# Another order of the last step and of the tail: exponentials, h2T of batch 6, v of batch 5

## The edit

In step 7, h2T of batch 6 goes to bank A instead of O[1], and so its transposes wait until ftok has been read out of A. ScalarE runs the four exponentials right behind the shift, and makes u of batch 6 behind them. The v of batch 5 leaves its place between the shift and PV and follows k of batch 6 in the tail; its gating on VectorE and its output add on GpSimd (POOL) move behind with it. On VectorE the mixing for k and the mixing for r are separate functions: the one for k of batch 6 runs between the two halves of PV's read-out, the one for r between the two normalizations of batch 7. In the tail the idle matmuls (keep_warm) are gone, TensorE has another order, and ScalarE does tanh of batch 6 between the two halves of u, and the last tanh behind both halves of the squared relu.

```diff
--- before.py
+++ after.py
@@ -186,7 +186,7 @@
 
 
         def h2T_bank(b):
-            return C if b < LAST - 1 else O[1]
+            return C if b < LAST - 1 else A
 
         def k_bank(b):
             return C if b < LAST - 1 else E[3]
@@ -318,9 +318,7 @@
                         pool.wait_ge(dve_xn0, 2)
                     at_least(pool, act_xn, t + 1)
                     rstd1_of(t + 2)
-                if t == LAST:
-                    gated_wv(LAST - 1)
-                if is_mixed(t - 2):
+                if is_mixed(t - 2) and t < LAST:
                     add_mix(t - 2)
                 if 0 < t + 1 < B:
 
@@ -329,6 +327,8 @@
                     pool.tensor_tensor(fT_lo[:], fT[:], fT_hi[:].bitcast(F32), ALU.subtract).then_inc(pool_fT_lo, 1)
                 if 0 <= t:
                     rstd2_of(t)
+            gated_wv(LAST - 1)
+            add_mix(LAST - 2)
             gated_wv(LAST)
             add_mix(LAST - 1)
 
@@ -402,15 +402,12 @@
                                    scale=before[:, m, b:b + 1], bias=modT[:, b, 2:3]).then_inc(act_u, 1)
 
             for t in STEPS:
-                if is_mixed(t - 2) and t < LAST:
+                if is_mixed(t - 2):
                     tanh(t - 2, slice(0, S), r_bank(t - 2)[:])
                 if t == 0:
 
                     act.wait_ge(pe_wT, 1)
                     act.copy(ffn_wT[:], C[:, 0:3 * P].rearrange("p (n d) -> p n d", n=3)).then_inc(act_wT, 1)
-                if t == LAST:
-                    tanh(t - 2, slice(0, S), r_bank(t - 2)[:])
-                    previous_token(t - 1, slice(0, S), h2T_bank(t - 1)[:], t - 1)
                 if 0 < t + 1 < B:
                     act.wait_ge(pe_xnT, t + 3)
                     act.wait_ge(pe_fT, t + 2)
@@ -422,7 +419,7 @@
                 if 0 <= t:
                     exp(t, 2)
                     exp(t, 3)
-                if is_mixed(t - 1) and t < LAST:
+                if is_mixed(t - 1):
                     if t == 1:
                         act.wait_ge(pool_mix, 6)
                     previous_token(t - 1, slice(0, S), h2T_bank(t - 1)[:], t - 1)
@@ -445,12 +442,12 @@
                         act.wait_ge(pool_sh2, 2 * t + h + 1)
                         normalize(xn2, t, blocks(h), rstd2, sh2, act_xn2)
 
-            for h in range(2):
-                if h == 0:
-                    tanh(LAST - 1, slice(0, S), r_bank(LAST - 1)[:])
-                previous_token(LAST, half(h), E[h][:, 0:H], LAST + h)
+            previous_token(LAST, half(0), E[0][:, 0:H], LAST)
+            tanh(LAST - 1, slice(0, S), r_bank(LAST - 1)[:])
+            previous_token(LAST, half(1), E[1][:, 0:H], LAST + 1)
             for h in range(2):
                 squared_relu(LAST + h, half(h), O[h][:, 0:H])
+            for h in range(2):
                 tanh(LAST + h, half(h), E[h][:, 0:H])
 
         @block.vector
@@ -503,7 +500,7 @@
                                             ALU.subtract, ALU.mult)
                 ins.then_inc(done, 1)
 
-            def mixed_tokens(n, b, cols, src):
+            def mixed_for_k(n, b, cols, src):
 
                 if n == 0:
                     dve.wait_ge(pool_mix, 6)
@@ -511,6 +508,9 @@
                 at_least(dve, pe_k, min(n, LAST))
                 dve.scalar_tensor_tensor(xkT[:, cols], src, now[:, 0, b:b + 1], u[:, b, 0, cols], ALU.mult,
                                          ALU.add).then_inc(dve_xk, 1)
+
+            def mixed_for_r(n, b, cols, src):
+
                 at_least(dve, pe_r, min(n, LAST))
                 dve.scalar_tensor_tensor(xrT[:, cols], src, now[:, 1, b:b + 1], u[:, b, 1, cols], ALU.mult,
                                          ALU.add).then_inc(dve_xr, 1)
@@ -603,12 +603,11 @@
                                       ALU.mult).then_inc(dve_nmx_row, 1)
                 if 1 < t + 2 < B:
                     stats1(t + 2)
-                if t == LAST:
-                    mixed_tokens(t - 1, t - 1, slice(0, S), h2T_bank(t - 1)[:])
-                if is_mixed(t - 2) and t + 2 >= B:
+                if is_mixed(t - 2) and t + 2 == LAST + 1:
                     gated_v(t - 2, slice(0, S), v_bank(t - 2)[:])
                 if is_mixed(t - 1) and t < LAST:
-                    mixed_tokens(t - 1, t - 1, slice(0, S), h2T_bank(t - 1)[:])
+                    mixed_for_k(t - 1, t - 1, slice(0, S), h2T_bank(t - 1)[:])
+                    mixed_for_r(t - 1, t - 1, slice(0, S), h2T_bank(t - 1)[:])
                 if 0 <= t:
                     at_least(dve, dve_x1, NT * t)
                     at_least(dve, pool_ve2, 4 * t)
@@ -625,11 +624,16 @@
                                                      ALU.mult, ALU.add).then_inc(dve_x1, 1)
                         dve.wait_ge(dve_x1, NT * t + 2 * h + 2)
                         stats(t, blocks(h), st2, mv2, dve_st2, dve_mv2, NT * t + 2 * h)
+                        if t == LAST and h == 0:
+                            mixed_for_k(LAST - 1, LAST - 1, slice(0, S), h2T_bank(LAST - 1)[:])
 
             normalize(xn2, LAST, 0, mv2, rstd2, pool_rstd2, 2 * LAST, dve_last_xn2)
+            mixed_for_r(LAST - 1, LAST - 1, slice(0, S), h2T_bank(LAST - 1)[:])
             normalize(xn2, LAST, 1, mv2, rstd2, pool_rstd2, 2 * LAST + 1, dve_last_xn2)
-            for h in range(2):
-                mixed_tokens(LAST + h, LAST, half(h), E[h][:, 0:H])
+            gated_v(LAST - 2, slice(0, S), v_bank(LAST - 2)[:])
+            for h in range(2):
+                mixed_for_k(LAST + h, LAST, half(h), E[h][:, 0:H])
+                mixed_for_r(LAST + h, LAST, half(h), E[h][:, 0:H])
             gated_v(LAST - 1, slice(0, S), v_bank(LAST - 1)[:])
             for h in range(2):
                 gated_v(LAST + h, half(h), O[h][:, 0:H])
@@ -693,7 +697,8 @@
 
             def k_of(b):
                 pe.wait_ge(dve_xk, b + 1)
-                pe.wait_ge(dve_xr, b + 1)
+                if b < LAST - 1:
+                    pe.wait_ge(dve_xr, b + 1)
                 pe.matmul(k_bank(b)[:], wkT, xkT[:], start=True, stop=True).then_inc(pe_k, 1)
 
             def v_of(b):
@@ -752,6 +757,7 @@
                     pe.wait_ge(dve_nmx, t + 1)
                     pe.transpose(O[0][:, 0:P].bitcast(F32R), nmx[:], ident_r[:]).then_inc(pe_nmx, 1)
                 if t == LAST:
+                    pe.wait_ge(dve_ftok, LAST + 1)
                     h2T_of(t - 1)
                 if is_mixed(t - 2) and t < LAST:
                     pe.wait_ge(act_tanh, t - 1)
@@ -763,9 +769,6 @@
                         rows = slice(32 * i, 32 * i + 2 * NT)
                         pe.matmul(E[i][:], ones_r[rows], nmx_row[rows].rearrange("p j s -> p (j s)"), start=False,
                                   stop=True, skip_group_check=True).then_inc(pe_shift, 1)
-                if t == LAST:
-                    pe.wait_ge(act_tanh, t - 1)
-                    v_of(t - 2)
                 if 0 < t + 1 < B:
                     pe.wait_ge(act_hT, t + 3)
                     pe.wait_ge(dve_ftok, t + 1)
@@ -777,8 +780,6 @@
                     pe.wait_ge(dve_ftok, t + 1)
 
                     for h in range(2):
-                        if t == LAST and h == 1:
-                            pe.wait_ge(dve_xr, LAST)
                         for k in range(NT):
                             if h == 0:
                                 pe.wait_ge(act_exp, NT * t + k + 1)
@@ -809,16 +810,15 @@
                 each_block(blocks(h), lambda j: O[h][:, blk(j % 2)], lambda j: kaT[:, blk(j)], wv_g[:], pe_v)
 
             k_of(LAST - 1)
+            pe.wait_ge(act_tanh, LAST - 1)
+            v_of(LAST - 2)
+            last_h2T(0)
             r_of(LAST - 1)
-            last_h2T(0)
+            last_h2T(1)
+            last_k(0)
             v_of(LAST - 1)
-            keep_warm(WARM[3])
-            last_h2T(1)
-            keep_warm(WARM[4])
-            last_k(0)
+            last_k(1)
             last_r(0)
-            keep_warm(WARM[5])
-            last_k(1)
             last_v(0)
             last_r(1)
             last_v(1)
```

## The program it belongs to

```python
mod = (silu(c) @ wmod).reshape(8, 6, 1, 128)          # sa, ca, ga, sb, cb, gb; |ga|, |gb| at least 0.25
h = layernorm(x) * (1 + ca) + sa
f = h @ W + b
e = f @ f.T + clip(|s - t|, 0, 10) * 0.01             # 512 x 512
x = x + ga * (softmax(e) @ f)
h = layernorm(x) * (1 + cb) + sb
hp = h shifted by one token (zeros ahead of the first)
r = sigmoid((mu_r * h + (1 - mu_r) * hp) @ W_r.T)
k = square(relu((mu_k * h + (1 - mu_k) * hp) @ W_k.T))
x = x + gb * (r * (k @ W_v.T))
```

## The kernel as it stood

| | |
|---|---|
| time, median of 3 runs | 124.11 us (123.38 to 124.25) |
| profiled execution, its own time | 122.97 us |
| its span | 121.2 us |
| busy: PE, PE weight loads | 110.5 us (91%), 88.7 us (73%) |
| busy: DVE, ACT, POOL | 89.6 us (74%), 84.3 us (70%), 56.9 us (47%) |
| granted TensorE clock, mean | 0.993 of full speed |
| chain that ended last, by engine | DVE 41%, PE 26%, ACT 17%, issue 10%, DMA 2%, POOL 2% |

### Profiler output for the unedited kernel

The page is one execution under the profiler, slowest core; times in us unless marked ns, Lnnn a source line. Parts: engine busy times, 40 slices in busy tenths (PEclk is TensorE's granted clock), DMA queues, the critical chain, the costliest instruction groups (busy, mean ns, idle before and its releaser), DMA issues.

```text
span 121.2 us, 2275 instructions
## 1 busy us (share of the span) xinstructions
PE 110.5 (91%) x694; PEld 88.7 (73%) x694; DVE 89.6 (74%) x328; ACT 84.3 (70%) x167; POOL 56.9 (47%) x128
## 2 busy tenths in 40 slices
PE   5989969987999999999999999999999997898980
PEld 4746739875967697959786878778787966696860
DVE  4877783895499929991999389956993499678691
ACT  4355669557986699569956997679776847734860
POOL 5513506723276096707681586238644075044240
PEclk9999999999999999999999999999999999999997
DMA  3860399000000003000300020001200300002006
GB/s 92 221 165 0 119 326 286 16 0 0 0 0 3 0 8 87 0 3 0 92 0 0 0 85 2 0 5 29 57 3 0 87 5 3 0 0 87 0 0 173
DMA packets 9963, 5.91 MB, mean 49 GB/s; under 512 B 848, under 2 KB 9696, under 8 KB 9952
## 3 DMA queue, kind: packets, MB, share of 16 engines
q1 hardware_dynamic: 9936, 5.78, 17.0%
q10 hardware_dynamic: 16, 0.00, 0.0%
HBM read 3.68 MB, written 2.11 MB: 48 GB/s over the span
## 4 chain that ended last, share of the span: by engine, by line
DVE 41%; PE 26%; ACT 17%; issue 10%; DMA 2%; POOL 2%; DVEq 0%; ACTq 0%; POOLq 0%
DVE scores L576 14%; ACT u L401 8%; ACT pT L356 7%; DVE xs L624 7%; PE pv L786 6%; DVE st L474 6%; PE bank_c L652 5%; DVE xrT L515 4%; PE scores L764 4%; DVE mx L576 2%; DMA xs<-in_L_attn_x_dram 2%; DVE nmx_row L601 2%; DVE mv L480 2%; PE scores L681 2%; DVE nmx L585 1%
## 5 line engine op out<-in xcount | busy, mean ns | idle before, releaser
L341 ACT ACTIVATE xn<-xs,sh,rstd 128x128 f32<-128x128 f32 x56 | 24.0, 507 | 10.4 <-POOL sh L263 10.4
L786 PE MATMUL pv<-ftok,pT 128*128 128x129 f32 x256 | 30.0, 276 | 0.1
L786 PEld LDWEIGHTS pv<-ftok,pT 128*128 128x128 f32 x256 | 29.3, 192 | 0.8 <-issue 0.8
L576 DVE CUSTOM_DVE_ANT_0 scores<-scores,bias 128x512 f32<-128x512 f32 x32 | 21.2, 721 | 0.8 <-PE scores L732 0.8
L356 ACT ACTIVATE pT<-scores 128x512 f32<-128x512 f32 x32 | 16.5, 604 | 7.2 <-PE scores L764 7.2
L261 POOL TENSOR_TENSOR rstd<-ve,neg_half 128x2 f32<-128x2 f32 (+1 forms) x21 | 16.9, 805 | 1.7
L258 POOL TENSOR_SCALAR ve<-mv 128x2 f32<-128x2 f32 (+1 forms) x21 | 4.0, 192 | 29.1 <-DVE mv L480 28.4
L512 DVE SCALAR_TENSOR_TENSOR xkT<-bank_c,now,u 128x512 f32<-128x512 f32 x6 | 4.5, 751 | 16.2 <-ACT u L401 16.2
L474 DVE BATCH_NORM_STATS2 st<-xs 128x6 f32<-128x128 f32 x64 | 14.8, 282 | 1.1 <-DMA xs<-in_L_attn_x_dram 0.6
L726 PE MATMUL scores<-fT_hi 128*128 128x512 f32 x32 | 15.4, 480 | 0.0
L329 POOL TENSOR_TENSOR fT_lo<-fT,fT_hi 128x512 fp32r<-128x512 f32 x7 | 8.9, 1268 | 7.9 <-ACT fT_hi L352 7.9
(11 more groups left out here) (111 smaller groups left out, 199.4 us busy)
## 6 DMA issues: line engine op xcount, KB each, us to landing
xs<-in_L_attn_x_dram SPq DMA_DIRECT2D x7, 256.0 KB, 5.8
out_dram<-ys SPq DMA_DIRECT2D x7, 256.0 KB, 2.3
gates<-gate_dram SPq DMA_DIRECT2D x1, 896.0 KB, 4.9
xs<-in_L_attn_x_dram SPq DMA_DIRECT2D x2, 128.0 KB, 2.2
wm<-in_L_wmod_dram SPq DMA_DIRECT2D x1, 256.0 KB, 3.0
out_dram<-ys SPq DMA_DIRECT2D x2, 128.0 KB, 2.3
wm<-in_L_wmod_dram SPq DMA_DIRECT2D x1, 128.0 KB, 2.6
wa<-in_L_attn_W_dram SPq DMA_DIRECT2D x1, 64.0 KB, 2.7
```

The source lines that it names most:

```text
L341: ins = act.activation(dst[:, j], xs[:, b, j], ACT.Identity, scale=rs[:, j:j + 1], bias=sh[:, j:j + 1])
L576: dve.tensor_tensor_reduce(E[i][:], E[i][:], bias[:, (NT - 1 - i) * P:(NT - 1 - i) * P + S], 1.0, LOWEST, ALU.add, ALU.max, mx[:, i:i + 1] ...
L786: mm = pe.matmul(O[h][:, j * (D + 1):(j + 1) * (D + 1)], pT[:, k, blk(2 * h + j)], ftok[:, k], start=(k == 0 and j == 0), stop=(k == NT - ...
```

## Expected

No single engine was taken as the limit, but a chain of exponentials, PV, VectorE's read-out and statistics of batch 7, and the tail's short halves. Terms 0.5 + 0.3 + 0.1 gave plus 0.9 us: 125.0 us, between 123.5 and 126.1.

## Measured

New time over old: 1.0097, so slower.

The changed kernel takes 124.87 us, median of 6 executions (124.27 to 125.22), against 123.69 us for the kernel before (6 executions, 123.38 to 124.25). The ratio is 1.0097, with a 95% interval of 1.0056 to 1.0139: about 1.2 us slower. Timed again later, the ratio was 1.0133 (1.0106 to 1.0160). The traced execution of the changed kernel took 124.27 us, with a span of 122.5 us (before: 122.97 us and 121.2 us).

A forecast was written before the change was run, and what follows sets the result against it.

The forecast's parts named there:

- The exponentials ahead of u: Head of step 7: without u of batch 6 ahead, exponentials start near 104.72 instead of 105.12, PV and first read-out follow, minus 0.4 us.
- The mixing for k between the halves of the read-out: VectorE: batch 6's 0.75 us mixing now splits the read-out; second reciprocal goes from 109.77 to about 110.1, plus 0.35 net.
- The mixing for r ahead of the second normalization: VectorE: 0.75 us of mixing goes where it waited only 0.60 us; normalization starts about 0.5 us later than 112.41.
- The gating of batch 5 ahead of the first half's mixing: VectorE's tail: 0.68 us of gating precedes a mixing that had some 0.4 us of idle time to give, plus 0.3.
- ScalarE's and TensorE's orders: Tail: square's wait, tanh delaying second u, and two groups of four transposed matmuls; plus 0.1 us together, overlapping VectorE's delay.
- The square's wait for v of batch 5: ScalarE's tail: the square of batch 6 must now wait for v of batch 5; counted within the plus 0.1 us.
- The strongest way to the other side: PV's second half ends late enough that mixing for k fits VectorE's wait; head's gain reaches the tail whole, 123.5 us.

## Review

### Why the prediction was right about the time, and where its steps missed

The prediction was 0.9 us slower, 125.0 us, counted from 124.11 us; measured were 1.2 us slower and 124.87 us, counted from 123.69. The direction came out right. That the size did too is in part luck: at full clock the traces show 0.70 us, less than forecast, and the rest (0.5 us here, 1.1 us on the other chip) has a cause that stands nowhere in the sum.

- **The exponentials ahead of u, minus 0.4 us.** Right: they start 0.58 us behind the shift instead of 0.99, and PV and the first read-out follow by 0.40 us each.
- **The mixing for k between the halves of the read-out, plus 0.35 net.** Mis-sized: the second reciprocal moved by 0.03 us against the shift. VectorE used to wait there for PV's second half: between the start of the aggregations (109.33 us) and the second reciprocal (109.77) lay 0.44 us, in the changed kernel 0.22 up to the mixing and 0.65 from its start to the reciprocal. So the mixing costs 0.43 us net instead of 0.75, and the head's 0.40 covers it. (It did not run under PV before, as the prediction says, but mostly ahead of it: from 105.26 to 106.01 us, with PV's start at 105.86.)
- **The mixing for r ahead of the second normalization, 0.5 us later.** Mis-sized: 0.03 us. With the stretch before it not delayed, the mixing fitted into VectorE's wait for GpSimd's 1/sqrt, 0.60 us in the kernel before.
- **The gating of batch 5 ahead of the first half's mixing, plus 0.3 us.** Right in size: the mixing of the first half starts 0.30 us later against the shift (9.56 instead of 9.26). But it does not add to the rest; the path to the end goes through the second half, where the delay has the cause of the next point.
- **ScalarE's and TensorE's orders, plus 0.1 us, since they overlap with VectorE's delay.** This is the step that failed: at full clock it is what the tail's loss consists of. They don't overlap, they chain. VectorE's mixing for r of batch 6 now ends at 113.09 us, TensorE's r of batch 6 starts behind it at 113.15, and the second half's transposes stand behind r, 0.29 us later than before against the shift (9.41 instead of 9.12). tanh of batch 6 needs r, and it overwrites the buffer that the gating of batch 5 reads, so it started only at 114.45, after 0.26 us in which ScalarE waited for that gating. The second half of u stands behind tanh, 0.68 us later than before against the shift, and the second k is later by the same 0.68. With tanh moved behind u, 0.38 us came back between the first reciprocal and the last add. With the new orders alone, in the kernel before, the time was unchanged (123.54 against 123.44 us). So it is the orders together with the later r and gating that cost; the later r and gating alone were not measured. The new order of the last halves (the last tanh behind both squared relus, r of the first half behind the second k) added another 0.26 us up to the last add, the difference between 0.68 and 0.94, and all but 0.02 of it came back between the last add and the end, which is 0.24 us shorter. That makes the tail's 0.70 us. The square's wait for v of batch 5, which the prediction counts here, cost nothing, and neither did the four matmuls of it that TensorE now has in the tail (four, where the prediction counts two groups of four): with v of batch 5 back ahead of PV the square started 0.31 us earlier against the shift, and the last add no earlier (15.01 us behind it, 15.00 in the changed kernel).
- **Not in the prediction: TensorE's clock.** Moving v of batch 5 away from between the shift and PV left TensorE there without work for 0.7 to 0.8 us, while it waited for the first exponential. Neither trace of the changed kernel itself has a fall. Two traces of close variants have one, the first with another order of ScalarE 9 us later, the second with two idle matmuls some 3 us ahead of PV: the granted clock is 1.00 up to PV and then 0.50 (1.2 instead of 2.4 GHz) for some 3 us, PV took 5.45 us instead of 3.88, and the last add came 1.2 us later. Of 12 executions of the changed kernel, 6 had a mean clock of 0.986 or less, of 55 of the kernel before none. With three idle matmuls in the stretch it was 1 of 12. In the two traces the clock comes back to 1.00 while PV's matmuls still run. The page "TensorE: Matmul & The Clock Gate" of the Trainium skill says in its Part 1 that the throttled state is the default one and that activity releases it. The traces agree in that the fall came behind a stretch without matmuls and ended in one with matmuls.

The main cause of the measured outcome is the empty wait of 0.83 us ahead of PV, behind which the clock falls in some executions: on one chip the changed kernel took 124.97 us, with three idle matmuls ahead of PV 123.86, and the kernel before 123.16. So 1.1 of 1.8 us hang on the empty wait, and 0.7 us on the longer tail. In the earlier comparisons the ratio to the kernel before was 1.0097 for the changed kernel and 1.0029 with idle matmuls in this wait and in the one ahead of the transpose of the maxima. That the wait is what costs is shown by filling it; that it costs through the clock rests on the two traces and on the mean clock of the executions.

The strongest way to the other side, that the mixing for k fits into VectorE's wait and the head's gain reaches the tail whole, came half true: the head's gain paid for the mixing, and nothing of it was left over.

Two things stay open. The first is the size of the gain. The fall costs 1.2 us by the traces and hits half of the executions, which makes 0.6 us on average, while filling the wait moved the medians by about 1 us. The six executions of the changed kernel under 0.99 took 124.96 to 125.27 us, the six others 124.27 to 125.03, and these others are mostly slower than those of the filled forms (mostly 123.5 to 124.4 us). The traces differ in how late step 7 begins, though up to about 102 us the kernels have the same instructions. The shift stood at 104.73, 105.00 and 105.10 us where the wait was empty and no fall followed, at 104.39 and 104.49 where one followed, and at 104.04, 104.32 and 104.72 in the filled forms. It may be that the executions that start early are those that are hit, so that a filled wait gives back more than the average; that was not tested.

The second is v of batch 5 itself. Put back ahead of PV it leaves no wait there, but the kernel took 124.64 us, 1.20 us more than the kernel before beside it, and 3 of 10 executions had a mean clock of 0.986. Where the clock fell in them is not known; they took 124.50 to 124.85 us, no longer than the others. The one traced began late, with the shift at 105.48 us, and its tail at full clock is that of the changed kernel. So it is not shown that moving v of batch 5 away is what lets the clock fall, or that putting it back would hold the clock up.

### What to carry to other kernels

An instruction in front of a critical one may be a filler: before it is moved away, look at what TensorE waits for behind it. Here v of batch 5 cost nothing where it stood, since PV waited for an exponential anyway, and the wait that it left empty cost 1.1 us until idle matmuls filled it. Nor is it enough to look at the gap alone: with v of batch 5 put back, some executions still had the low clock. When work moves along one engine's list, follow every buffer that it reads and every list that its result heads: on ScalarE a tanh of 0.6 us with two late inputs delayed the whole second half, although each engine by itself had room.

### What was unexpected of the hardware

TensorE's clock fell to 0.50 behind an empty stretch of only 0.8 us, in two traces, and by the mean clock (under 0.99) only in some executions of one and the same kernel: 6 of 12 in the changed kernel, 4 of 4 with another order of ScalarE 9 us later, 2 of 4 with another order of the last halves, 3 of 6 with two idle matmuls in the wait before. With three idle matmuls in the stretch it was 1 of 12, with five in two stretches none of 20, and with v of batch 5 in it 3 of 10. A wait of 0.8 us ahead of the transpose of the maxima is in the kernel before too, and none of its 55 executions was under 0.99. Behind the last matmul, where it costs nothing, the clock falls as well: in the kernel before at 119.5 us, the last matmul having ended at 117.60. A single traced execution can miss a fall altogether, as those of the changed kernel did (clock 1.00); the mean granted clock of every execution shows that there was one, but not where.
